# Cross-attention layer: stacks of three products on two halves of the partitions, and an earlier place for the copies of the maxima

**Profiler page.** How to read it: one execution, slowest core, us unless ns; L and a number is a source line. 1 busy time by engine, 2 the same in 40 slices (tenths; PEclk the granted TensorE clock), 3 DMA queues, 4 the chain that set the end, 5 groups by cost and what they waited for, 6 DMA issues and landing times.

```text
span 1406.6 us, 25182 instructions
## 1 busy us (share of the span) xinstructions
PE 1304.9 (93%) x6656; PEld 794.6 (56%) x6656; DVE 997.4 (71%) x2010; ACT 903.2 (64%) x1670; POOL 376.7 (27%) x316
## 2 busy tenths in 40 slices
PE   5599998999898998999999999999998998899998
PEld 4355554555555554546465555555555444688887
DVE  3677776887676777778777877778686664666664
ACT  4176666675666666667676757676766567567664
POOL 7322222222222232323232323232221003222221
PEclk9699999999999999999999999999999999999999
DMA  4928583858484848484858584858484852222221
GB/s 114 138 52 142 115 144 91 150 110 151 104 144 100 150 88 147 107 149 108 150 115 154 108 158 96 158 112 156 104 151 83 153 127 85 76 90 75 75 89 60
DMA packets 80272, 164.54 MB, mean 117 GB/s; under 512 B 18801, under 2 KB 22385, under 8 KB 80241
## 3 DMA queue, kind: packets, MB, share of 16 engines
q1 hardware_dynamic: 75072, 162.06, 57.7%
q10 hardware_dynamic: 5168, 2.11, 0.6%
HBM read 45.10 MB, written 34.08 MB: 56 GB/s over the span
## 4 chain that ended last, share of the span: by engine, by line
PE 71%; DMA 14%; SPq 5%; issue 3%; DVE 3%; ACT 2%; ACTq 1%; POOL 0%; DVEq 0%; POOLq 0%
PE sc_ps L1090 16%; PE pv_ps L1101 14%; PE mx_ps L1077 13%; DMA stacks<-m_both 10%; SPq L267 4%; DMA stacks<-parts 3%; PE t_ps L1021 3%; PE xc_ps L1047 3%; PE t_ps L1002 2%; PE pv_ps L1157 2%; PE sc_ps L1136 2%; PE xc_ps L1157 2%; PE mx_ps L1136 2%; PE xc_ps L1198 2%; PE t_ps L1026 2%
## 5 line engine op out<-in xcount | busy, mean ns | idle before, releaser
L775 DVE TENSOR_REDUCE neg_max<-mx_ps 128x1 f32<-128x512 f32 x1012 | 656.8, 683 | 284.1 <-PE mx_ps L1077 281.5
L584 ACT ACTIVATE probs<-sc_ps 128x512 f32<-128x512 f32 x1024 | 589.6, 601 | 403.7 <-PE sc_ps L1090 400.2
L1090 PE MATMUL sc_ps<-stacks 128*128 128x512 f32 x1024 | 452.5, 443 | 53.9 <-DMA stacks<-m_both 49.8
L1077 PE MATMUL mx_ps<-stacks 126*128 126x512 f32 x1012 | 418.3, 414 | 15.5 <-DMA stacks<-parts 13.8
L1090 PEld LDWEIGHTS sc_ps<-stacks 128*128 128x128 f32 x1024 | 196.3, 192 | 271.5 <-ACT probs L584 154.9
L1101 PE MATMUL pv_ps<-probs,v_ones 128*32 128x512 f32 x2048 | 278.8, 617 | 0.9 <-ACT probs L584 0.9
L1077 PEld LDWEIGHTS mx_ps<-stacks 126*128 126x128 f32 x1012 | 195.6, 193 | 67.7 <-DVE neg_max L775 26.9
L433 POOL TENSOR_TENSOR ctx_parts<-ctx_raw,ctx_parts 128x512 fp32r<-128x512 f32 x32 | 41.5, 1297 | 407.9 <-ACT ctx_parts L562 407.9
L1101 PEld LDWEIGHTS pv_ps<-probs,v_ones 128*32 128x32 f32 x2048 | 40.6, 108 | 89.0 <-issue 64.8
L425 POOL TENSOR_TENSOR ln_parts_k<-ln_k,ln_parts_k 128x512 fp32r<-128x512 f32 x32 | 41.6, 1301 | 150.0 <-ACT ln_parts_k L558 150.0
L418 POOL TENSOR_SCALAR tok_k<-tok_k,mv_k,rstd_k 128x256 f32<-128x256 f32 x60 | 73.0, 1227 | 2.7 <-POOL rstd_k L412 2.7
(11 more groups left out here) (116 smaller groups left out, 1580.0 us busy)
## 6 DMA issues: line engine op xcount, KB each, us to landing
stacks<-parts SPq DMA_DIRECT2D x512, 128.0 KB, 4.7
ctx_scratch<-pv_sb SPq DMA_DIRECT2D x64, 256.0 KB, 4.9
kv_in<-in_ctx_dram SPq DMA_DIRECT2D x16, 512.0 KB, 6.4
x_in<-in_x_dram SPq DMA_DIRECT2D x16, 512.0 KB, 7.2
q_mid<-ln_q SPq DMA_DIRECT2D x16, 512.0 KB, 2.9
q_res<-q_mid SPq DMA_DIRECT2D x16, 512.0 KB, 4.9
ctx_raw<-ctx_scratch SPq DMA_DIRECT2D x32, 256.0 KB
inv_sum<-inv_scratch SPq DMA_DIRECT2D x32, 256.0 KB
```

What stands on the lines that cost most here:

```text
L584: act.activation(probs[:, s % 2, j, :], sc_ps[j % 2][:, :], ACT.Exp, scale=SCALE).then_inc(exp_done, 1)
L775: dve.tensor_reduce(neg_max[:, g % 2, 0, j * KC + c:j * KC + c + 1], source[:, :], AX_X, ALU.max, negate=True).then_inc(mx_done, 1)
L1077: pe.matmul(target[:, :], q_rows[:, c * P:(c + 1) * P], k_rows, start=True, stop=True).then_inc(mx_made, 1)
L1090: pe.matmul(sc_ps[j % 2][:, :], k_rows[:, c * P:(c + 1) * P], q_rows, start=True, stop=True).then_inc(sc_made, 1)
```

**Old kernel.**

| | before |
|---|---|
| median of three runs | 1397.03 us |
| profiled execution, its own time | 1408.47 us |
| its span in the trace | 1406.6 us |
| mean granted TensorE clock | 0.975 |
| TensorE matmuls, busy | 1304.9 us (93%) |
| VectorE, busy | 997.4 us (71%) |
| ScalarE, busy | 903.2 us (64%) |
| GpSimd, busy | 376.7 us (27%) |
| hardware queue q1, share of 16 DMA engines | 57.7% |

**Computes.**

```python
q = transpose(x + pos_enc);  kv = transpose(ctx + pos_enc)
q = layer_norm(q, ln_q_g, ln_q_b);  kv = layer_norm(kv, ln_kv_g, ln_kv_b)
Q, K, V = split(q @ Wq), split(kv @ Wk), split(kv @ Wv)      # 16 heads, DH = 16
attn = einsum('bhqd,bhkd->bhqk', Q, K) / sqrt(DH)
ctx = einsum('bhqk,bhkd->bhqd', softmax(attn, axis=-1), V)
r = ctx.reshape(B, Tq, C) @ Wo + q
h = layer_norm(r, ffn_ln_g, ffn_ln_b)
out = transpose(gelu(h @ W1 + b1, approximate=False) @ W2 + b2 + r)
```

**Modification.** The product lo-lo is left out, so a head's stack has three products, 48 rows, and two rows more for the maxima. Heads of even j have their stack in partitions 0 to 63, those of odd j in partitions 64 to 127, so that two heads share one tile, and a matmul takes 48 (max-score) or 50 rows (score) of one half. The max-score that follows the score of head j is now that of head j^1, and so is of the other half; the columns of the maxima are numbered to fit. The stacks are filled with twelve copies a group instead of eight, each half as large, and the maxima of a group are placed with two copies instead of one. ScalarE issues them at the end of the third step of a group, where it did so in the middle of the fourth. With rows that are never written left out, GpSimd's clearing shrinks to two fills of ones; the feed-forward layer's splits move to other buffers.

```diff
--- before.py
+++ after.py
@@ -30,9 +30,9 @@
 D = 16
 HG = 4
 EPS = 1e-5
-TERMS = 4
-REST = TERMS * D
-MROW = P - 2
+TERMS = 3
+HALF = P // 2
+MROW = TERMS * D
 DMA = 16
 
 
@@ -48,12 +48,15 @@
     F = W1.shape[1]
     FT = F // P
     LEAD = KC + 2
-    STACK = TERMS * DMA
+    STACK = TERMS * CT * DMA
     SCALE = float(D) ** -0.5
 
 
     HPT = H // CT
     PAIR = HG // CT
+
+    def column(j, c):
+        return (j % CT * PAIR + j // CT) * KC + c
 
     def head(g, j):
         return j % CT * HPT + g * PAIR + j // CT
@@ -94,7 +97,8 @@
         hi = {"k": parts[:, 0], "q": parts[:, 2]}
         lo = {"k": parts[:, 1], "q": parts[:, 3]}
 
-        stacks = sb("stacks", [P, NG, 2, PAIR, CT, T], F32R)
+        stacks = sb("stacks", [P, NG, 2, PAIR, T], F32R)
+        act_lo_1 = sb("act_lo_1", [P, FT, T], F32R)
         v_ones = sb("v_ones", [P, KC, H, 2 * D])
         probs = sb("probs", [P, 2, HG, T])
         neg_max = sb("neg_max", [P, 2, 2, HG * KC])
@@ -200,9 +204,9 @@
         w2_split = [parts[:, 2 + i].rearrange("p t (f c) -> p (t f) c", c=C) for i in range(2)]
         out_buf = x_in
         h_full, act_full = ln["k"], probs[:, 0]
-        h_hi, h_lo = stacks[:, 0, 0, 0], stacks[:, 0, 1, 0]
-        act_hi = [stacks[:, 1 + i, 0].rearrange("p i t n -> p (i t) n") for i in range(2)]
-        act_lo = [stacks[:, 1 + i, 1].rearrange("p i t n -> p (i t) n") for i in range(2)]
+        h_hi, h_lo = stacks[:, 0, 0], stacks[:, 0, 1]
+        act_hi = [stacks[:, 1 + i].rearrange("p k i n -> p (k i) n") for i in range(2)]
+        act_lo = [stacks[:, 3].rearrange("p k i n -> p (k i) n"), act_lo_1[:, :, :]]
         up_ps, down_ps = sc_ps + mx_ps, [pv_ps, xc_ps]
 
         r_loaded = [sem("r_loaded0"), sem("r_loaded1")]
@@ -259,13 +263,15 @@
 
                     if not (isinstance(b, int) and b == 0):
                         wait_apart(sp, sc_made, unit_of(b, (g + 1) * KC, 0) - UNITS)
+                    else:
+                        sp.wait_ge(cleared, CT)
                     for i in range(PAIR):
                         rows = slice((g * PAIR + i) * D, (g * PAIR + i + 1) * D)
-                        for kp in range(2):
-                            for qp in range(2):
-                                to = (2 * kp + qp) * D
-                                sp.dma_start(stacks[to:to + D, g, :, i, :, :].bitcast(F32),
-                                             parts[rows, kp:qp + 3:qp + 2 - kp, :, :].bitcast(F32)
+                        for t in range(CT):
+                            for term, (kp, qp) in enumerate(((0, 0), (0, 1), (1, 0))):
+                                to = t * HALF + term * D
+                                sp.dma_start(stacks[to:to + D, g, :, i, :].bitcast(F32),
+                                             parts[rows, kp:qp + 3:qp + 2 - kp, t, :].bitcast(F32)
                                              ).then_inc(stacked[PAIR * g + i], DMA)
 
                 def store_pv(b, g):
@@ -453,22 +459,17 @@
                 pool.memset(v_ones[:, :, :, D:2 * D], 1.0).then_inc(consts, 1)
                 pool.wait_ge(consts, 6)
 
-                pool.memset(stacks[REST:P, 0, 1].bitcast(F32), 0.0).then_inc(cleared, 1)
-                pool.memset(stacks[REST:P, 0:2, 0].bitcast(F32), 1.0).then_inc(cleared, 1)
+                for t in range(CT):
+                    ones = slice(t * HALF + HALF // 2, (t + 1) * HALF)
+                    pool.memset(stacks[ones, :, 0].bitcast(F32), 1.0).then_inc(cleared, 1)
                 pool.wait_ge(cleared, 2)
                 inv_std(0, "k")
                 inv_std(0, "q")
                 for n in "kq":
                     for t in range(CT):
                         ln_rest(0, n, t)
-                pool.wait_ge(rest_done["q"], 2)
-                pool.memset(stacks[REST:P, 2:NG, 0].bitcast(F32), 1.0).then_inc(cleared, 1)
-                pool.wait_ge(cleared, 3)
                 add_pos(1, "k")
                 add_pos(1, "q")
-                pool.wait_ge(pos_added["q"], 2)
-                pool.memset(stacks[REST:P, 1:NG, 1].bitcast(F32), 0.0).then_inc(cleared, 1)
-                pool.wait_ge(cleared, 4)
                 tokens(1)
                 def ln_rests(b):
                     for n in "kq":
@@ -587,8 +588,10 @@
                 def place_max(b, g):
 
                     act.wait_ge(mlo_done, b * NG + g + 1)
-                    act.dma_start(stacks[MROW:MROW + 2, g, 1, :, :, :].bitcast(F32),
-                                 m_both[:, :].bitcast(F32)).then_inc(m_placed[g], DMA)
+                    for part in range(2):
+                        act.dma_start(stacks[MROW + part:P:HALF, g, 1, :, :].bitcast(F32),
+                                     m_both[part * HG * KC:(part + 1) * HG * KC, :].bitcast(F32)
+                                     ).then_inc(m_placed[g], DMA)
 
                 def take_pv(b, g, first=False):
                     act.wait_ge(pv_made, b * STEPS + (g + 1) * KC)
@@ -668,10 +671,6 @@
                         if more and s in (10, 11, 12, 13):
                             take_tok(b + 2, "k" if s < 12 else "q", s % 2)
                         exp(b, s, 1, first)
-                        if s % KC == 3 and s + 1 < STEPS:
-                            place_max(b, (s + 1) // KC)
-                        elif s % KC == 3 and not last:
-                            place_max(b + 1, 0)
                         if not last:
                             if s == 1:
                                 take_ln(b + 1, "k", 1)
@@ -690,6 +689,10 @@
                         if s == 0 and not first:
                             take_pv(b - 1, NG - 1)
                         exp(b, s, 3, first)
+                        if s % KC == 2 and s + 2 < STEPS:
+                            place_max(b, (s + 2) // KC)
+                        elif s % KC == 2 and not last:
+                            place_max(b + 1, 0)
                         if not last:
                             if s == 0:
                                 take_ln(b + 1, "k", 0)
@@ -772,7 +775,7 @@
                     if c == 0 and j == 0 and not (first and g < 2):
                         dve.wait_ge(mt_made, b * NG + g - 1)
                     source = (mx_ps + sc_ps)[j] if fresh else mx_ps[j % 2]
-                    dve.tensor_reduce(neg_max[:, g % 2, 0, j * KC + c:j * KC + c + 1], source[:, :],
+                    dve.tensor_reduce(neg_max[:, g % 2, 0, column(j ^ 1, c):column(j ^ 1, c) + 1], source[:, :],
                                       AX_X, ALU.max, negate=True).then_inc(mx_done, 1)
 
                 def repeat_max(b, g):
@@ -790,9 +793,9 @@
                 def split_max(b, g, first=False):
 
                     if g >= 1:
-                        dve.wait_ge(m_placed[g - 1], b * DMA + DMA)
+                        dve.wait_ge(m_placed[g - 1], (b + 1) * 2 * DMA)
                     elif not first:
-                        dve.wait_ge(m_placed[NG - 1], b * DMA)
+                        dve.wait_ge(m_placed[NG - 1], b * 2 * DMA)
                     dve.wait_ge(mhi_done, b * NG + g + 1)
 
                     dve.scalar_tensor_tensor(m_both[:, :], m_hi[:, :].bitcast(F32), lo_rows[:, 0:1],
@@ -1073,7 +1076,8 @@
                         pe.wait_ge(mx_done, unit_of(b, q, j) - 3)
 
                     target = (mx_ps + sc_ps)[j] if fresh else mx_ps[j % 2]
-                    k_rows, q_rows = (stacks[0:MROW, g, n, j // CT, j % CT, :] for n in (0, 1))
+                    rows = slice((j ^ 1) % CT * HALF, (j ^ 1) % CT * HALF + MROW)
+                    k_rows, q_rows = (stacks[rows, g, n, j // CT, :] for n in (0, 1))
                     pe.matmul(target[:, :], q_rows[:, c * P:(c + 1) * P], k_rows,
                               start=True, stop=True).then_inc(mx_made, 1)
 
@@ -1081,12 +1085,13 @@
 
                     g, c = s // KC, s % KC
                     if c == 0 and j == 0:
-                        pe.wait_ge(m_placed[g], b * DMA + DMA)
+                        pe.wait_ge(m_placed[g], (b + 1) * 2 * DMA)
                     if first and s == 0 and j < 2:
                         pe.wait_ge(mx_done, LEAD * HG)
                     else:
                         pe.wait_ge(exp_done, unit_of(b, s, j) - 1)
-                    k_rows, q_rows = (stacks[:, g, n, j // CT, j % CT, :] for n in (0, 1))
+                    rows = slice(j % CT * HALF, j % CT * HALF + MROW + 2)
+                    k_rows, q_rows = (stacks[rows, g, n, j // CT, :] for n in (0, 1))
                     pe.matmul(sc_ps[j % 2][:, :], k_rows[:, c * P:(c + 1) * P], q_rows,
                               start=True, stop=True).then_inc(sc_made, 1)
 
@@ -1280,8 +1285,6 @@
                         max_scores(0, q, j, fresh=True)
                         if (q, j) == (KC, 2):
                             transpose_max(0, 0, first=True)
-                    if q == KC - 1:
-                        pe.wait_ge(cleared, 4)
                 batch(0, first=True)
```

**After the run.** New time over old: 1.070, so slower.

The changed kernel takes 1496.7 us (median of four runs, 1485.59 to 1513.93), beside 1393.74 us for the kernel before: a ratio of 1.070, 95% interval 1.058 to 1.082; the ratio leaves out the run of 1513.93 us, which was in a slower state of the chip. It is slower by about 100 us, where 125 us less were forecast. The profiled execution took 1489.26 us, its span is 1487.5 us, and its mean granted TensorE clock 0.896, where it was 0.975.

What follows compares the result with a forecast made beforehand. TensorE was taken to set the pace in the batches, with VectorE next, limiting the gain to 140 us; 15 us were added for ScalarE's wait and the stack fill: 1397 - 140 + 15 = 1272 us, range 1225 to 1345.

Steps and rivals of the forecast that it cites:

- Score and max-score will run side by side on the two halves.: TensorE in the batches: each pair was expected to overlap; 2,036 matmuls, about 480 us, would give back 240 if perfect.
- TensorE, 192 of 200 us busy, sets the pace, and VectorE comes next at 78%; it can be brought to 90%, which gives 140 us.: Batches: TensorE's savings are capped by VectorE, hardly over 90% busy; 1,050 us becomes 910, so 140 us less.
- Issuing the copies earlier removes most of 50 us of waiting.: Copies of the maxima, half a step to a step earlier: most of TensorE's 50 us standing for them goes.
- 1 us a batch for ScalarE's standing and the stack fill together: End of the third step and stack fill: ScalarE's wait for split maxima and less hiding time cost 15 us in all.
- A quarter less stack bytes; the fill has less time to hide in.: Stack fills: bytes fall by a quarter, in twelve copies a group instead of eight, with fewer microseconds to hide in.
- The other side that I named: Halves don't overlap; two more shape changes in 256 steps cost 77 us against at most 50 won: 1425 us; slower 0.06.

**Why the prediction was wrong.**

The main cause: the overlap of the two halves works, but a large part of the spare time that it makes falls where TensorE must wait for ScalarE, and changes of tile shape take more of it, so that it bought about 27 us at full clock; and matmuls over half the rows left TensorE at half clock for 309 us of the run instead of 70, which took back more. With full-height matmuls and all else of the change kept, the kernel took 1450 us at a granted clock of 0.975, against 1497 us at 0.896. The rest of the loss of some 100 us lies in the copies of the maxima and the transfers around them: moving the copy alone cost 18 us (1418 against 1400 for the kernel before), and the three-deep stacks with their second copy 32 us more (1450). These parts hold in this order only: with full-height matmuls and the copies put back to their late place the kernel took 1498 us.

- **"Score and max-score will run side by side on the two halves."** Right. At full clock the two mostly start within 0.1 us of each other, and two pairs take 0.66 us where four matmuls took 1.02: a third less, where perfect overlap would have been half.
- **"TensorE, 192 of 200 us busy, sets the pace, and VectorE comes next at 78%; it can be brought to 90%, which gives 140 us."** This is the step that failed. A busy share does not say that shorter matmuls make shorter steps. Each step has two blocks of scores around the value products, and the scores of the second need the banks of the first, which ScalarE has to read out. Against full-height matmuls in the same kernel, at full clock, the overlap took 4.8 us a batch from the first block and only 1.6 from the second, where TensorE waits for the exponentials (83.1 us in the run, 50.0 in the same kernel with full-height matmuls, 2.0 before the change). The stretches between gave back 4.3 us a batch, most of it in changes between half-height and full-height work, about 0.2 us for each piece. What stayed was some 1.8 us a batch by the steps' lengths (73.0 to 71.2), 27 us in 15 batches, where 140 were forecast. VectorE's share fell from 78% to 69 or 70%.
- **The clock was left out of the sum.** The changed kernel spent 309 us at half clock, the kernel before 70. Idleness is not the whole reason. With all scores and max-scores one after the other in one half, TensorE was 95% busy, its matmuls 0.23 us apart at full clock, and the granted clock was 0.79; with full-height matmuls, at 91% busy, it was 0.975. In both the clock fell at the end of a pause of TensorE or just behind it; with full height it was back after 3.4 us each time in the batches, in one half it stayed down for up to 136.5 us, of which TensorE worked 136.0. Issuing each max-score twice made the kernel slower still (1521 us) and left the clock at 0.91 to 0.94. The Trainium skill ("TensorE: Matmul & The Clock Gate", Part 1) has the slow level for an idle engine and the fast one for a busy engine. By that rule the serial half-height run should have been back at full clock early in that stretch; it was not, and the measurement decides.
- **"Issuing the copies earlier removes most of 50 us of waiting."** Right for the wait, wrong for the time. Moved alone, it cut the wait from 49.8 to 12.2 us, but ScalarE stood 68 us for VectorE's split of the maxima, and the kernel took 1418 us. I had allowed 1 us a batch for ScalarE's standing and the stack fill together; in that run the four third steps of a batch (of each group of four steps, the one at whose end the copy now stands) grew by 5.8 us in all, partly by waits for stacks, and the four fourth steps gave back 4.6. The second copy adds its own issue, 0.52 us, to the same place.
- **"A quarter less stack bytes; the fill has less time to hide in."** The fill became quicker, and this hurt. SyncE reached the input loads (two of 512 KB) about 1.7 us sooner in relation to the copies of the maxima of the second group, which are small but awaited (0.04 us behind them instead of 1.75, medians); these copies then ended 6.4 us after their issue instead of 2.6 (medians; 1.7 to 5.4 before, the shorter the later the loads came). Holding the loads back until these copies had landed brought this to 3.4 us and the kernel from 1497 to 1479 us. With the copies left at their late place, full-height matmuls and the new fills gave 1498 us, with 105 us of waiting for the maxima (49.8 before the change) and a granted clock of 0.938.
- **The other side that I named** (no overlap, and 0.15 us for each change of tile shape, 1425 us) was half right: the halves overlap, and a change of shape cost about 0.2 us. That its 1425 us lie on the measured side is luck: it had the loss because the halves would not overlap, and no term for the clock or for the later landing of the copies.

What stays open: how the second copy and the quicker fill share the 32 us, since neither was tried alone; and whether it is the number of rows used or the half-height tile as such that keeps the clock down, since the two went together in all runs.

**What to carry to other kernels.**

Before a faster TensorE is priced, go through a step block by block and ask what the next block waits for: a block that needs a bank which ScalarE has yet to empty can't be brought forward. Look at the granted clock of any variant that packs small matmuls side by side; in this kernel matmuls over half the rows stayed at half clock for up to 136.5 us while the engine was busy. And when a transfer gets quicker, ask which transfer its queue will start next, and whether a small awaited copy is on its way just then.

**What was not expected of the hardware.**

Full-height and half-height matmuls of 512 columns follow one another at the same 0.23 us when the clock is full, but in one serial half the granted clock was 0.79 at 95% busy, and at full height 0.975 at 91%. Behind a pause, the half-height run stayed at half clock through as much as 136.5 us of nearly unbroken work; the full-height run was back after 3.4 us each time in the batches. Maxima of 16 KB in 512-byte packets, most of which take 27 ns each, need 6.4 us to land when two loads of 512 KB start at their side (the changed kernel, two copies, median), and in the kernel before (one copy) 3.3 to 5.4 us when the first load started within 1.8 us of them, and 1.7 to 1.8 us when it started 2.2 us or more behind.
